# The first residual of queries and keys moved from GpSimd to VectorE, read straight from PSUM

## The edit

The queries' scale, D1 to the power -0.5, is multiplied into the weights `q1` once, at the start. ScalarE evicts each projection once, as bf16. VectorE computes the first residual in one operation from the PSUM bank, (bank + bias) - rounded part, into `qk32`; ScalarE rounds it to the second bf16 part. GpSimd keeps only the second residual. The banks of queries and keys are released to TensorE by `A.r1`, VectorE's residual, in place of ScalarE's eviction. In the slot tables the first residuals stand in slots 11 and 13, the roundings in 13 and 15.

```diff
--- before.py
+++ after.py
@@ -50,7 +50,7 @@
 
 
 AT = {"x_stats": 0, "x_moments": 0, "x_rstd": 0, "y0": 3, "y1": 5, "x_turn": 6, "yt": 7, "q": 9, "qev": 9, "k": 11,
-      "kev": 11, "v": 12, "vev": 12, "rest10": 5, "rest11": 9, "q_mid": 12, "k_mid": 16, "rest20": 15, "rest21": 16,
+      "kev": 11, "v": 12, "vev": 12, "rest10": 11, "rest11": 13, "q_mid": 13, "k_mid": 15, "rest20": 15, "rest21": 16,
       "v1": 1, "yr": 22, "m0T": 16, "max0": 18, "m1T": 2, "max1": 4, "sums0": 19, "divide0": 20, "copy0": 18,
       "sums1": 3, "divide1": 5, "copy1": 2, "anT": 9, "anc": 9, "wo": 13, "z": 13, "z_stats": 13, "z_moments": 14,
       "z_rstd": 15, "zn0": 15, "zn1": 18, "xs": 21, "key0": 21, "key1": 24, "key2": 26, "key3": 28, "key4": 28,
@@ -60,13 +60,13 @@
       "down1": 19, "down2": 21, "down3": 24, "down4": 25, "down5": 28, "down6": 30, "take0": 23, "take1": 30,
       "gather": 1, "acc": 15, "acc_stats": 18, "acc_moments": 18, "acc_rstd": 15, "en0": 20, "en1": 24, "eg": 26,
       "x_add": 26}
-TAIL = AT | {"x_turn": 7, "rest10": 6, "rest11": 12, "k_mid": 15, "rest21": 15, "v1": 4, "yr": 24, "max0": 14,
+TAIL = AT | {"x_turn": 7, "k_mid": 15, "rest21": 15, "v1": 4, "yr": 24, "max0": 14,
       "max1": 1, "divide0": 21, "sums1": 2, "anT": 7, "anc": 8, "wo": 14, "z": 12, "z_rstd": 14, "zn0": 16, "zn1": 19,
       "xs": 20, "key0": 17, "key1": 17, "key2": 18, "key3": 24, "key4": 25, "place0": 32, "place1": 32, "place2": 34,
       "place3": 35, "scatter": 2, "xd0": 14, "xd1": 15, "xt0": 13, "xt1": 16, "weights": 3, "up0": 15, "up3": 21,
       "relu0": 15, "relu3": 21, "down1": 20, "down4": 26, "down5": 27, "take0": 27, "gather": 3, "acc": 12,
       "acc_stats": 16, "acc_moments": 17, "acc_rstd": 16, "en1": 22, "eg": 22, "x_add": 28}
-START = AT | {"x_turn": 7, "rest10": 6, "rest11": 12, "k_mid": 15, "rest21": 15, "v1": 3, "yr": 24, "wo": 12, "z": 12,
+START = AT | {"x_turn": 7, "k_mid": 15, "rest21": 15, "v1": 3, "yr": 24, "wo": 12, "z": 12,
       "z_stats": 12, "z_moments": 13, "zn0": 17, "xs": 20, "place2": 30, "xd0": 14, "xt0": 8, "xt1": 16, "weights": 6,
       "up0": 15, "up3": 21, "relu0": 15, "relu3": 21, "down4": 27, "en1": 23, "eg": 24}
 
@@ -974,11 +974,6 @@
                                 out=WD[:, k, :], out_offset=None, in_=scr_w,
                                 in_offset=bass.IndirectOffsetOnAxis(ap=WIX[c % 2][:, k:k + 1], axis=0)
                                 ).then_inc(E.weights, 16)
-                    for h in range(2):
-                        if (c := due(f"rest1{h}", g)) is not None:
-                            pool.wait_ge((A.qev, A.kev)[h], c + 1)
-                            pool.tensor_tensor(qk32[h][:, :], qk32[h][:, :], PQ[h][:, 0, :],
-                                               ALU.subtract).then_inc(A.r1, 1)
                     if (c := due("z_rstd", g)) is not None:
                         power_off(A.var2, A.rstd2, c + 1, ve2, rs2, 1)
                     for h in range(2):
@@ -1209,17 +1204,19 @@
                             act.wait_ge(A.parts, 2 * c)
                             act.wait_ge(A.scr, 192 * c)
                         b = bank[AT_BANK["q", c]]
-                        act.activation(PQ[0][:, 0, :], b[:, :], ACT.Identity, bias=wt("bq")[:, 0:1],
-                                       scale=float(D1) ** -0.5)
-                        act.activation(qk32[0][:, :], b[:, :], ACT.Identity, bias=wt("bq")[:, 0:1],
-                                       scale=float(D1) ** -0.5).then_inc(A.qev, 1)
+                        act.activation(PQ[0][:, 0, :], b[:, :], ACT.Identity,
+                                       bias=wt("bq")[:, 0:1]).then_inc(A.qev, 1)
                     if (c := due("kev", g)) is not None:
                         act.wait_ge(A.k, c + 1)
                         if c > 0:
                             act.wait_ge(A.parts, 2 * c)
                         b = bank[AT_BANK["k", c]]
-                        act.activation(PQ[1][:, 0, :], b[:, :], ACT.Identity, bias=wt("bk")[:, 0:1])
-                        act.activation(qk32[1][:, :], b[:, :], ACT.Identity, bias=wt("bk")[:, 0:1]).then_inc(A.kev, 1)
+                        act.activation(PQ[1][:, 0, :], b[:, :], ACT.Identity,
+                                       bias=wt("bk")[:, 0:1]).then_inc(A.kev, 1)
+                    for h, name in enumerate(("q_mid", "k_mid")):
+                        if (c := due(name, g)) is not None:
+                            act.wait_ge(A.r1, 2 * c + (1 + h))
+                            act.activation(PQ[h][:, 1, :], qk32[h][:, :], ACT.Copy).then_inc(A.mid, 1)
                     if (c := due("anc", g)) is not None:
                         act.wait_ge(A.anT, c + 1)
                         act.activation(ANT[:, :], bank[AT_BANK["anT", c]][:, :], ACT.Copy).then_inc(A.anc, 1)
@@ -1778,7 +1775,7 @@
                         at = AT_BANK["q", c]
                         pe.wait_ge(A.copied, c + 1)
                         pe.matmul(room(at)[:, :], wt("q1"), YT1[:, :], start=True, stop=True).then_inc(A.q, 1)
-                        held[at] = (A.qev, c + 1)
+                        held[at] = (A.r1, 2 * c + 1)
                     if (c := due("anT", g)) is not None:
                         at = AT_BANK["anT", c]
                         pe.wait_ge(A.norm1, 2 * c + 2)
@@ -1788,7 +1785,7 @@
                         at = AT_BANK["k", c]
                         pe.wait_ge(A.copied, c + 1)
                         pe.matmul(room(at)[:, :], wt("k1"), YT1[:, :], start=True, stop=True).then_inc(A.k, 1)
-                        held[at] = (A.kev, c + 1)
+                        held[at] = (A.r1, 2 * c + 2)
                     if (c := due("wo", g)) is not None:
                         at = AT_BANK["wo", c]
                         pe.wait_ge(A.anc, c + 1)
@@ -2299,10 +2296,14 @@
                         if c > 0:
                             dve.wait_ge(A.zn, c)
                         moments(st2, mv2, ve2, chain(A.link_z, c, 2), A.var2, 1)
-                    for h, name in enumerate(("q_mid", "k_mid")):
-                        if (c := due(name, g)) is not None:
-                            dve.wait_ge(A.r1, 2 * c + (1 + h))
-                            dve.tensor_copy(PQ[h][:, 1, :], qk32[h][:, :]).then_inc(A.mid, 1)
+                    for h, name in enumerate(("q", "k")):
+                        if (c := due(f"rest1{h}", g)) is not None:
+                            dve.wait_ge((A.qev, A.kev)[h], c + 1)
+                            if c > 0:
+                                dve.wait_ge(A.parts, 2 * c)
+                            dve.scalar_tensor_tensor(out=qk32[h][:, :], in0=bank[AT_BANK[name, c]][:, :],
+                                                     scalar=wt("b" + name)[:, 0:1], in1=PQ[h][:, 0, :],
+                                                     op0=ALU.add, op1=ALU.subtract).then_inc(A.r1, 1)
                     if (c := due("acc_stats", g)) is not None:
                         dve.wait_ge(E.acc, c + 1)
                         stats(lambda t: AC[:, t, :], st3, chain(E.link_ln, c, 2))
@@ -2369,7 +2370,8 @@
                                                      [CK, HJ, CK])).then_inc(setup_done, 1)
                 link.close()
                 dve.wait_ge(x_loaded, 16 * (PAIRS - 2))
-                dve.tensor_scalar(wt("bq"), wt("bq"), float(D1) ** -0.5, None, ALU.mult).then_inc(x_of[0], PAIRS - 2)
+                dve.tensor_scalar(wt("bq"), wt("bq"), float(D1) ** -0.5, None, ALU.mult)
+                dve.tensor_scalar(wt("q1"), wt("q1"), float(D1) ** -0.5, None, ALU.mult).then_inc(x_of[0], PAIRS - 2)
 
             dve.wait_ge(x_first, 32)
             dve.memset(tick[:, :], 0.0).then_inc(x_of[0], 2)
```

## The computation

```python
q = (src @ Wq + bq).reshape(B, T, N_HEAD, HEAD_DIM)      # 16 heads of 8
k = (src @ Wk + bk).reshape(B, T, N_HEAD, HEAD_DIM)
v = (src @ Wv + bv).reshape(B, T, N_HEAD, HEAD_DIM)
scale = HEAD_DIM ** (-0.5)
scores = jnp.einsum('bqhd,bkhd->bhqk', q, k) * scale
probs = jax.nn.softmax(scores, axis=-1)
attn = jnp.einsum('bhqk,bkhd->bqhd', probs, v).reshape(B, T, D_MODEL)
attn = attn @ Wo + bo
x = _layer_norm(src + attn, ln1_g, ln1_b)
# then a router picks one of four experts for every token
```

## Baseline

| | |
|---|---|
| time, median of 3 runs | 1385.53 us (1381.43 to 1387.48) |
| the profiled execution | 1388.31 us, its span 1386.5 us |
| TensorE matmuls busy | 1101.5 us (79%) |
| VectorE busy | 933.9 us (67%) |
| ScalarE busy | 807.7 us (58%) |
| GpSimd busy | 651.9 us (47%) |
| chain of waits that ended last | PE 36%, DVE 27%, POOL 10%, issue 9%, DMA 6%, ACT 6% |

### Profiler output for the unedited kernel

One profiled execution on the slowest core, in us unless ns is written; L12 is line 12 of the kernel. 1 busy time (PEld: TensorE's weight loads), 2 busy tenths in 40 slices (PEclk: granted clock), 3 DMA queues, 4 the chain that ended last, 5 costly groups with the idle time before them and its releaser, 6 DMA issues.

```text
span 1386.5 us, 29723 instructions
## 1 busy us (share of the span) xinstructions
PE 1101.5 (79%) x10496; PEld 713.0 (51%) x10496; DVE 933.9 (67%) x2961; ACT 807.7 (58%) x1818; POOL 651.9 (47%) x679
## 2 busy tenths in 40 slices
PE   3799999987446669789888888888888887889752
PEld 3576666665312226455555555555455554555552
DVE  6567777766355576778888887778888766674321
ACT  4666565645215557666676766667676666577432
POOL 5434444445532134546555455645646454354452
PEclk9799999997556879989999999999999999899777
DMA  8000000000221224333334233333423344232223
GB/s 274 9 2 2 2 2 1 2 2 1 82 81 48 71 96 139 118 108 97 117 112 130 78 110 112 118 96 112 126 82 106 114 121 141 91 102 91 92 89 88
DMA packets 116338, 116.69 MB, mean 84 GB/s; under 512 B 9289, under 2 KB 100041, under 8 KB 116041
## 3 DMA queue, kind: packets, MB, share of 16 engines
q1 hardware_dynamic: 103336, 76.41, 17.8%
q0 software_dynamic: 11008, 36.81, 8.3%
q10 hardware_dynamic: 1848, 1.57, 0.4%
HBM read 73.01 MB, written 42.15 MB: 83 GB/s over the span
## 4 chain that ended last, share of the span: by engine, by line
PE 36%; DVE 27%; POOL 10%; issue 9%; DMA 6%; ACT 6%; SPq 4%; ACTq 0%; POOLq 0%; DVEq 0%
DVE NM L2170 8%; PE bank L1629 4%; PE bank L1651 4%; PE bank L1590 3%; PE bank L1604 3%; DMA scr_m<-MH 2%; PE bank L1409 2%; DVE st L2082 2%; SPq L715 2%; DVE RAW L2223 2%; PE bank L1351 2%; DVE st L2230 1%; POOL rs L846 1%; PE bank L1421 1%; POOL scr_x L949 1%
## 5 line engine op out<-in xcount | busy, mean ns | idle before, releaser
L2170 DVE TENSOR_REDUCE NM<-bank 128x2 f32<-128x512 f32 x512 | 342.1, 684 | 137.2 <-PE bank L1657 132.8
L1183 ACT ACTIVATE PBS<-bank 128x512 f32<-128x512 f32 x512 | 299.5, 600 | 217.0 <-PE bank L1651 213.9
L1651 PE MATMUL bank<-QS,KS 50*128 50x256 bf16 x1024 | 198.7, 286 | 87.8 <-DVE NM L2170 40.5
L846 POOL TENSOR_TENSOR rs<-ve,half 128x4 f32<-128x4 f32 x80 | 81.6, 1020 | 354.9 <-DVE ve L2091 265.7
L1657 PE MATMUL bank<-KS,QS 48*128 48x256 bf16 x1024 | 204.7, 294 | 17.1 <-DMA KS<-scr_k 8.8
L1651 PEld LDWEIGHTS bank<-QS,KS 50*128 50x128 bf16 x1024 | 63.3, 96 | 223.3 <-issue 106.4
L1629 PE MATMUL bank<-PBS,V 128*32 128x256 f32 x2048 | 151.5, 418 | 0.7 <-ACT PBS L1183 0.7
L949 POOL DMA_INDIRECT scr_x<-XS,POS x64 | 63.6, 994 | 60.5 <-DVE POS L2145 39.5
L1165 ACT ACTIVATE HB<-bank,W 128x128 f32<-128x128 f32 x256 | 73.3, 375 | 32.2 <-PE bank L1590 32.2
L1629 PEld LDWEIGHTS bank<-PBS,V 128*32 128x32 f32 x2048 | 56.6, 116 | 53.5 <-issue 22.6
L1590 PE MATMUL bank<-XT,W 128*128 128x128 f32 x512 | 77.5, 299 | 4.8 <-ACT HB L1165 2.7
(11 more groups left out here) (296 smaller groups left out, 2541.1 us busy)
## 6 DMA issues: line engine op xcount, KB each, us to landing
QS<-scr_q SPq DMA_DIRECT2D x64, 192.0 KB
KS<-scr_k SPq DMA_DIRECT2D x60, 192.0 KB
XD<-scr_x SPq DMA_DIRECT2D x16, 448.0 KB
scr_q<-PQ SPq DMA_DIRECT2D x32, 192.0 KB, 2.1
scr_k<-PQ SPq DMA_DIRECT2D x30, 192.0 KB, 2.1
scr_q<-PQ SPq DMA_DIRECT2D x32, 128.0 KB, 1.9
scr_y<-YB SPq DMA_DIRECT2D x16, 256.0 KB, 2.3
scr_k<-PQ SPq DMA_DIRECT2D x30, 128.0 KB, 1.9
```

What stands on the lines that cost most here:

```text
L846: pool.tensor_tensor(rs_[:, :], ve_[:, :], half[:, 0:ve_.shape[1]], ALU.pow).then_inc(rstd_sem, 1)
L1183: act.activation(PB[i % PB_SLOTS][:, :, :], bank[1 + i % 2][:, :].rearrange("p (k t) -> p k t", k=2), ACT.Exp).then_inc(A.e, 1)
L1651: last_s = pe.matmul(bank[1 + s % 2][:, k * T:(k + 1) * T], KS[(n - 1) % 2][r, b, s // 2, k * P:(k + 1) * P], QS[(n - 1) % 2][r, b, s // 2 ...
L2170: dve.tensor_reduce(NM[:, 2 * b + qt, h:h + 3:2], bank[3 + i % 2][:, :].rearrange("p (u t) -> p u t", u=2), AX_X, ALU.max, negate=True).th ...
```

## Measured

Run time went up by 3.2%.

The changed kernel took 1426.99 us (median, 1424.02 to 1430.8) beside 1384.13 us for the one before: a ratio of 1.0318, 95% interval 1.0284 to 1.0353, 43 us slower. The profiled execution of after has a span of 1422.2 us; before it was 1386.5 us.

What follows compares the result with a forecast made beforehand. The prediction took TensorE to set the pace, busy 87 of 100 us in the slice shown. It summed 1385.5 + 16 (waits left) + 8 (ScalarE's late exponentials) - 10 (returned) = 1399.5 us, and predicted 1399 us, range 1375 to 1420.

Steps and rivals of the forecast that it cites:

- the place and the mechanism: Slot 13: keys' bank 6 freed behind Z and statistics, stalling first transposes and ScalarE in 12 units, 27 to 37 us gross.
- the step that failed: Pricing the first transposes' wait for bank 6: some 32 us, half caught up, 16 us left, plus 8 for ScalarE.
- 8 us for ScalarE: ScalarE's copy of the first transposes stands ahead of its next exponentials; 8 us added for those coming late.
- The size of one wait: First transposes in slot 13 start 3.1 us later, at the least 2.2 us after the output projection.
- The catching up: Half of some 32 us of TensorE's stall is regained in later waits the unit had anyway, 16 us left.
- The missing clock: The forecast sum held no term for slower TensorE matmuls behind the first transposes' waits.
- the gain on the other side: Vanishing waits and shorter evictions on VectorE, ScalarE and TensorE: at most 10 to 20 us off, 10 counted.
- The term that was named for TensorE: Before the output projection: values' eviction comes 0.68 us earlier, so TensorE's 8.9 us of waiting should go.
- The rival explanation: VectorE's residual and ScalarE's roundings cause the loss; release alone would stay within 0.5% of before; no chance given.

## Review

### Why the kernel became 3.2% slower, and where the prediction was right and wrong

A unit, below, is the work for two sequences; every engine walks through it in 32 slots, each in its own program order. By the first transposes are meant those of the sorted tokens, which TensorE makes right behind the output projection.

**The main cause** is the release of one PSUM bank. Keys and the first transposes share bank 6. The change frees it only when VectorE has read it, in slot 13, and in VectorE's order that read stands behind row reductions, the sum Z that the layer norm takes (it waits for the output projection) and four statistics. TensorE stood idle for it 42.9 us in 12 units, and ran at a lower clock behind it. With that late release alone put into the kernel before, by a 0.06 us memset and no arithmetic moved, the kernel took 1433.62 us beside 1385.1; with all of the changed arithmetic, the residual in slot 12 and the banks swapped so that the first transposes never waited for VectorE, it took 1373.0. So the release is enough to make the loss, and without it there is none.

**Right: the place and the mechanism.** The prediction said that the keys' bank would be freed only in slot 13, behind Z and the statistics, that its next user was the first transpose of sorted tokens, that ScalarE would stall with TensorE, and that 12 units would show it. The trace of the changed kernel has exactly 12 such waits, and ScalarE's wait for those transposes went from 48.9 to 99.0 us.

**Wrong: the step that failed** is the price of that wait. The prediction took 32 us of waiting, half of it caught up later in waits that the unit had anyway, so 16 us left, and 8 us for ScalarE: 24 us in all, with no term for the clock. The wait, the discount and the clock were each mis-sized, as the next three paragraphs show. Against the kernel with the same arithmetic and no such wait, the stretch of the 12 units was 734.29 - 686.36 = 47.9 us longer in the traces: 36.7 us of idle time and 11.2 us of slower matmuls.

*The size of one wait.* It was put at 2.2 to 3.1 us, 27 to 37 us in all. Measured were four waits of 2.57 and eight of 4.08 us, 42.9 us in all. The 3.1 us came from one timeline of the kernel before; in that unit the wait was 4.08 us. There VectorE had the queries' residual, 0.74 us at 696.30 us, further ahead in its queue, which the estimate had left out, and TensorE's idle time before the output projection had shrunk from 0.68 to 0.45 us, so that it came to the wait earlier. Counted from the start of that projection, Z began 2.68 us later (701.44 against 698.76) where the kernel before had 2.13 (700.29 against 698.16) and the estimate, with VectorE's cast gone, 1.72.

*The catching up.* It exists, but in the full units compared here it is a small, nearly fixed amount and not a share of the wait. With the same arithmetic and a granted clock of 1.00, a unit without the wait left TensorE 8.53 us idle (60.49 - 51.96), one with a wait of 1.84 us 9.01, one with 2.44 us 9.61; the changed kernel's unit with 4.08 us, at a lower clock, had 11.41. So 1.2 to 1.4 us were caught up each time. The place is TensorE's wait for VectorE's row maxima: 2.7 us in the first of these units, 0.9 us in the next two and 1.3 us in the last. Over the 12 units of the changed kernel, 6 of the 42.9 us were caught up against the kernel without the wait, and 11 against the kernel before, in place of 16 of 32. Where only the late release was added to the kernel before, hardly any was: a wait of 2.86 us brought 2.83 us of idle time. ScalarE stopped with TensorE (its copy of the transposes waited 6.47 us in the unit that was followed) and VectorE behind both (3.71 us), which is already in TensorE's idle time; 8 us for ScalarE alone can't be told apart in it.

*The missing clock.* In the stretch of the unit at which the kernel before had a granted clock of 1.00, the changed one had 0.59 over the 6 us behind the wait (between the two levels, 1.2 and 2.4 GHz); four transposes took 1.09 us in place of 0.60 and the matmuls behind them, which weigh the values, 1.94 in place of 1.07. Over that whole unit the same matmuls took 54.16 us in place of 52.20. The kernel before with the late release alone had 0.50, 0.71 and 0.66 behind three of its waits. The Trainium skill, "TensorE: Matmul & The Clock Gate", section "Part 1: The HAM clock gate", says that the clock is set by how busy the engine has been recently; this trace agrees, as the clock fell with an idle stretch of 4.08 us and rose again under work. What a fall costs is shown by two units of the kernel with the residual ahead of Z in slot 13: both wait 2.44 us, and the one in which the clock fell took 62.93 us in place of 61.52, all of the difference in its matmuls. In the changed kernel the slower matmuls are 6.6 us more than in the kernel before and 11.2 us more than in the one without the wait, so the idle time is the larger part of the loss. The waits are not the only thing that lowers the clock: it fell in some full units of the kernel without them too (0.97, 53.26 us of matmuls for 51.96), and what set it off there was not looked for.

**Roughly right: the gain on the other side.** The prediction allowed at most 10 to 20 us off, and counted 10, for VectorE's lost waits for GpSimd and ScalarE's shorter evictions. Without the wait for VectorE the kernel is 1385.1 - 1373.0 = 12 us faster than before. It does not come as an even gain per unit. VectorE's 11.5 us of waiting for GpSimd lay in three units of the kernel before (3.65, 3.49 and 4.38 us, ended at 581.5, 1118.8 and 1174.1 us), at the two ends of the full stretch; those three units took 14.4 us less in the trace of the kernel without the wait (167.5 to 153.0 us), while the seven full units between took 4.7 us more (421.06 to 425.73). That kernel has the swapped banks and the residual in slot 12 too, and which part of the arithmetic gives or costs what was not tried. The term that was named for TensorE did not come in full: its wait for the values' eviction went from 8.9 us to 5.9 us in the change, and not to nothing. In the unit that was followed ScalarE now starts that eviction as soon as TensorE's projection of the values ends, at 698.0 us, so that TensorE waits for the eviction itself.

The prediction of 1399 us is thus too low by 28 us. The direction holds; the wait was sized too small, half of it was discounted where little was caught up, and the clock was left out.

**The rival explanation**, the moved arithmetic, is ruled out for the loss. A residual from PSUM took 746 ns and two of them a unit replace casts of 753 ns; VectorE's busy time rose by 7.7 us of 933.9 in the profiled executions. The kernel that keeps all of it and loses only the wait is faster than before; in its full units the arithmetic, with the new slot and banks, costs at most the 4.7 us over seven units just named.

The repair is not to free the bank before VectorE has read it. The Trainium skill, "PSUM — Partial Sum Buffer", section "PSUM bank collisions raise a hardware error", has the rule to guard PSUM by bank and quadrant with semaphores, whichever addresses are touched; no run here shows a collision. Under that rule the reader's place in its own queue, or the bank, has to move, and both were measured: 1377.06 us with the first, 1373.0 us with both.

### What to carry to other kernels

When the reader of a PSUM bank moves to another engine, the bank's release moves to that engine's program order: look up who writes the bank next, and what stands ahead of the new reader in its queue, before you count the arithmetic. Do not discount a share of a wait of the busiest engine: look for the later wait of the same unit that can shrink in return, and count no more than that (here 1.2 to 1.4 us a unit, whether the wait was 1.84 or 4.08 us). Then add the slower matmuls behind it where the trace shows that the clock falls (here some 1.4 to 2 us a unit). A table that gives banks and slots to many items is the cheap place to mend it: one slot and one bank swap here were worth 54 us (1426.99 to 1373.0 us, from two sets of runs).

### What the runs showed of the hardware that was not expected

- Behind a wait of 4.08 us TensorE had a granted clock of 0.59 for the next 6 us, with full work queued (busy 6.04 of 6.04 us), and it was back at 1.00 in the window from 712 us.
- A wait of the same length sometimes brought the low clock and sometimes not. Behind waits of 2.44 us the four transposes took 0.63 us in some units and 0.82 to 1.09 us in others, and behind waits of 1.84 us likewise (0.63, and 0.96 to 1.09). A unit with such a fall took 1.4 us longer behind the same wait (62.93 for 61.52 us, and 62.30 for 60.92 us).
